# Router work of two token chunks moved into the end of the aggregation rounds

## The chip, the cores and the metric

The kernel runs on one core of a Trainium2 chip. The metric is the time of one launch on the device in microseconds, lower is better. Three runs of the kernel before gave 542.68 us in the median (541.19 to 543.19).

## The reference

Two layers over 3125 rows of 256 float32 values:

```
x = x + gnn(layernorm(x))     # h = xn @ W.T;  out[i] = sum over edges (i, j) of h[j] / sqrt(deg_i deg_j)
x = x + ffn(layernorm(x))     # 8 experts, top 2 of softmax(xn @ router_w.T), weights renormalised to sum 1
                              # expert: gelu(t @ w1 + b1) @ w2 + b2;  the ffn adds its own input too
```

There are 50000 directed edges (25000 drawn ones in both directions) and one loop at each row, and the index arrays are sorted by destination.

## The kernel before

The rows of x lie in SBUF as `X`, 25 tiles of 128 rows. PE is the matmul engine, DVE the vector engine, ACT the scalar engine, POOL GpSimd and SP the queue that issues most DMAs. Every engine has a program of its own, written out in order, and the engines are held to each other by semaphores alone; an engine that waits holds all that stands behind in its program.

**The first part** (to 308 us) ends in the aggregation round, a hardware loop over `R` rounds (here R is 1). PE builds a count matrix tile by tile (L1445), ACT copies it, a DMA transposes it, and PE multiplies it with the features (L1427): 125 aggregates, five blocks `ab` of source tiles times 25 target tiles, each of 10 matmuls. DVE adds each aggregate to its tile of `X` (`accumulate`, L1089). Four PSUM banks hold aggregates, so PE can begin an aggregate once the one four before it is added. Steps t = 25 to 30 of the loop are a tail without counts. In steps 26 to 30 the last block is added, five tiles (a chunk) a step, and DVE takes `bn_stats` of each chunk when it is complete (L1115).

**The router part** (308 to 398 us) treats the 25 tiles as five chunks of five tiles:

- DVE makes means, variances and `rstd` of all 25 tiles at once (`layernorm_second`), with a square root on ACT (L792).
- ACT writes the normalised rows `xn2` (`normalise_chunk`, L800), PE transposes them (`turn_rows`, L1485), ACT copies the transposes (`copy_turned`, L809), PE multiplies with the router weights (`route`, L1493: 20 float32 matmuls of 8 columns per chunk).
- DVE subtracts the row maximum (`shift_logits`, L1126), ACT takes exponentials (L822), DVE normalises them and finds the two largest (`pick`, L1142 to L1169, 26 small instructions one behind the other). PE counts the ranks of the rows at each expert (`rank`, L1501 to L1504), DVE turns them into row numbers (`place`, L1174 to L1181).
- ACT and DVE split the rows into two float16 parts (`first_rows` L817, `second_rows` L1133), and POOL scatters them with ten indirect DMAs a chunk (L701), 50 in all. A chunk's ten wait for its row parts and its places.
- Beside that the expert weights are scaled by powers of two (`weight_powers`, `spread_powers`, with a matmul on PE between them, L1513) and split (`first_parts` L829 on ACT, `second_parts` L1188 on DVE).
- Small tables (iotas, ones, a triangle matrix) are written by POOL after the round, since they lie in memory that the round uses (`arena`). DVE and PE wait for all 13 of them.

**The expert part** (from 400 us) loads the scattered rows and runs 56 tiles of two expert matmuls. It begins when all 50 scatters have landed.

Of the kernel before, what the change touches and what calls it, by code (L numbers as in the profile page):

```python
# [17 lines left out]
I32 = mybir.dt.int32  # L18
# [8 lines left out]
def gnn_moe(nc, x, src, dst, W, router_w, w1, b1, w2, b2, out):  # L27
# [40 lines left out]
    with ctx:  # L68
# [150 lines left out]
        tri = moe(P, [P], F16)  # L219
        ones16 = moe(P, [P], F16)  # L220
        trif = moe(P, [P], F32)
        rev8 = moe(P, [BT, NE], F32)
        eoff = moe(P, [BT, NE], F32)
        elist = moe(P, [MT, NE], F32)
        tok2 = moe(P, [NT], I32)
        jtab = moe(P, [MT], F32)
        lane = moe(P, [1], F32)
        live = moe(P, [1], F32)
        dead = moe(P, [1], F32)
        logits = moe(P, [BT, NE], F32)  # L230
        probs = moe(P, [BT, NE], F32)
# [6 lines left out]
        carry = moe(P, [NE], F32)  # L238
        carry16 = moe(P, [2, NE], F16)
        m12 = moe(P, [4, BT], F32)  # L240
# [10 lines left out]
        xshift = moe(P, [NT], F32)  # L251
# [16 lines left out]

        padrow = sb("padrow", [1, TAB - EP], F32)
# [23 lines left out]
        lt3 = sb("lt3", [P, NT], F32)  # L293
        done = sb("done", [1, 1], F32)
# [67 lines left out]
        s_tabs = sem("expert_tables_ready")  # L362
        s_norm = sem("row_shifts_ready")
        s_n2 = sem("second_normalised_rows_ready")
# [59 lines left out]
        TABS = 13  # L424
# [18 lines left out]
        def turn_slot(c, q):  # L443
            return bank[q][:, c % 2 * D:(c % 2 + 1) * D]

        def logit_slot(c):
            return bank[7 - 2 * (c % 2)][:, c * MUL:(c + 1) * MUL]
# [141 lines left out]
        def _(pool):  # L589
# [63 lines left out]

            R = pool.value_load(roundsI[0:1, 0:1], min_val=1, max_val=MAXR)
# [11 lines left out]
            k = [0]  # L666

            def table(ins):
                k[0] += 1
                ins.then_inc(s_tabs, 1)  # L670

            def count_up(tile, pattern, mult, base=0):
                table(pool.iota(tile, pattern=pattern, base=base, channel_multiplier=mult,
                                allow_small_or_imprecise_dtypes=True))

            count_up(rev8[:], [[0, BT], [-1, NE]], 0, NE)
            count_up(eoff[:], [[0, BT], [REG, NE]], 0)
            count_up(tok2[:], [[2 * P, NT]], 2)
            table(pool.memset(trif[:], 1.0))
            table(pool.memset(ones16[:], 1.0))  # L680
            table(pool.memset(carry[:], 0.0))
            table(pool.memset(carry16[:], 0.0))
            table(pool.memset(rows16[:, :, :, 2 * D:ROW], 0.0))
            table(pool.memset(zrow[:], 0))
            count_up(lane[:], [[0, 1]], 1)
            pool.wait_ge(s_tabs, k[0])
            table(pool.affine_select(out=tri[:], in_=trif[:], compare_op=ALU.is_gt, fill=0.0, base=0,
                                     pattern=[[1, P]], channel_multiplier=-1))
            count_up(jtab[:], [[1, MT]], 0)
            count_up(elist[:], [[0, MT], [1, NE]], 0)  # L690
            assert k[0] == TABS
# [29 lines left out]
        def _(act):  # L721
# [53 lines left out]

            def copy_counts(r, t):
# [6 lines left out]

            act.wait_ge(s_rounds, 1)
# [6 lines left out]
            act.wait_ge(s_var, 2)  # L791
            act.activation(lt2[:], lt1[:], ACT.Sqrt).then_inc(s_std, 1)  # L792

            def normalise_chunk(c):
                for q in range(BT):
                    t = c * BT + q
                    if c >= 2:
                        act.wait_ge(s_tr2, t - 2 * BT + 1)
                        act.wait_ge(s_xlo, t - 2 * BT + 1)
                    act.activation(xn2[:, t % (2 * BT), :], X[:, t, :], ACT.Identity, bias=xshift[:, t:t + 1],  # L800
                                   scale=rstd[:, t:t + 1]).then_inc(s_n2, 1)

            def copy_turned(c):
                for q in range(BT):
                    t = c * BT + q
                    act.wait_ge(s_tr2, t + 1)
                    if c >= 2:
                        act.wait_ge(s_lg, c - 1)
                    act.activation(turned[c % 2][:, q, :, :], turn_slot(c, q).rearrange("p (k n) -> p k n", k=KD),  # L809
                                   ACT.Copy).then_inc(s_xT2, 1)  # L810
# [9 lines left out]
            def exponentials(c):  # L820
                act.wait_ge(s_ex, c + 1)
                act.activation(probs[:], logits[:], ACT.Exp).then_inc(s_exd, 1)  # L822
# [9 lines left out]
            act.wait_ge(s_norm, 1)  # L832
            normalise_chunk(0)
            copy_turned(0)
            act.wait_ge(s_n2, BT)
# [42 lines left out]
        def _(dve):  # L878
            dve.sem_inc(s_hc, HR)
            dve.sem_inc(s_aa, AF)  # L880
            count = [0]
# [117 lines left out]
            def layernorm_second(R):  # L999

                dve.wait_ge(s_stat, R * NT)
# [582 lines left out]
```

## Time and profile before

| | |
|---|---|
| profiled execution | 542.84 us, its span 541.1 us |
| median of three runs | 542.68 us |
| mean granted TensorE clock | 0.834 |
| PE, DVE, ACT, POOL busy | 72%, 73%, 50%, 32% of the span |
| last accumulate of the round ends | 308.74 us |
| first and last scatter begin | 331.47 and 397.35 us |
| first expert matmul begins | 403.49 us |

Times in the rows are microseconds from the start of the span. The rows of the timeline merge like instructions that follow each other (x5 is five of them), and in square brackets stands how long the engine was idle before, and what ended it. The granted clock (PEclk) is a share of the full 2.4 GHz: 1.00 is 2.4 GHz, 0.50 is 1.2 GHz.

### The profile page before, as it was taken

To read this page: it belongs to the slowest core of one execution; us is meant where nothing else is said; L and a number is where in the kernel's file an instruction comes from. 1 tells how busy PE (TensorE), PEld (TensorE's weight loads), DVE (VectorE), ACT (ScalarE), POOL (GpSimd) and SP (SyncE) were. 2 spreads that over 40 slices of the span, in tenths; PEclk is the share of its full clock that TensorE was granted. 3 is DMA by queue.
4 is the path that set the end of the run, shared out by engine and by line. 5 is a ranking of instruction groups with operands and counts; after the bars stand their busy time and mean duration, and the time that the engine had idled before them with its cause. 6 is when DMAs were issued, how large, how long until landed. Compare 5 with 4: busy or idle time off the path is not lost.

```text
span 541.1 us, 12569 instructions
## 1 busy us (share of the span) xinstructions
PE 389.9 (72%) x3866; PEld 327.1 (60%) x3866; DVE 396.5 (73%) x912; ACT 268.1 (50%) x684; POOL 175.7 (32%) x213
## 2 busy tenths in 40 slices
PE   2255899645799999999999788620019999999800
PEld 1153787434599999999998678520017777777600
DVE  3999966599788888888836748879905555555585
ACT  0699059546555555555510088660007667666500
POOL 4145026560000000000000103777732888655610
PEclk9999579856799999999999955555557999999955
DMA  6910000028756855755586031224335666776589
GB/s 207 376 65 30 2 2 0 1 64 189 143 124 89 157 101 122 130 134 117 86 227 197 1 99 42 98 99 157 120 77 94 131 140 141 148 131 138 175 281 353
DMA packets 149143, 67.46 MB, mean 125 GB/s; under 512 B 122762, under 2 KB 145232, under 8 KB 148956
## 3 DMA queue, kind: packets, MB, share of 16 engines
q1 hardware_dynamic: 139292, 52.53, 41.2%
q0 software_dynamic: 5760, 14.14, 8.1%
q10 hardware_dynamic: 4032, 0.03, 0.6%
q8 instruction: 34, 0.56, 0.4%
q14 instruction: 25, 0.20, 0.1%
HBM read 21.18 MB, written 18.76 MB: 74 GB/s over the span
## 4 chain that ended last, share of the span: by engine, by line
PE 56%; DVE 15%; issue 8%; DMA 7%; POOL 4%; SPq 4%; ACT 4%; POOLq 0%; ACTq 0%; DVEq 0%
PE bank L1427 25%; PE bank L1540 8%; PE bank L1552 7%; PE bank L1445 5%; POOL dispatched_rows L701 4%; PE bank L1413 4%; DMA arena<-arena 3%; SPq L554 3%; PE bank L1381 3%; DVE second L940 2%; DVE X L1338 1%; PE bank L1403 1%; ACT arena L780 1%; DMA arena<-expert_rows 1%; DMA expert_rows<-arena 1%
## 5 line engine op out<-in xcount | busy, mean ns | idle before, releaser
L1427 PE MATMUL bank<-arena 128*128 128x256 f16 x1250 | 149.9, 274 | 2.5 <-DMA arena<-arena 2.5
L780 ACT ACTIVATE arena<-bank 128x400 f16<-128x400 f32 x200 | 88.2, 507 | 82.9 <-PE bank L1445 75.5
L1427 PEld LDWEIGHTS bank<-arena 128*128 128x128 f16 x1250 | 118.6, 98 | 15.7 <-issue 2.7
L1540 PE MATMUL bank<-arena 128*128 128x128 f16 x672 | 62.4, 230 | 37.5 <-DMA arena<-dispatched_rows 34.4
L1089 DVE SCALAR_TENSOR_TENSOR X<-bank,rsdown,X 128x256 f32<-128x256 f32 x125 | 58.1, 481 | 31.5 <-PE bank L1427 31.5
L1540 PEld LDWEIGHTS bank<-arena 128*128 x672 | 49.6, 100 | 50.5 <-issue 40.3
L710 POOL DMA_INDIRECT expert_rows<-arena x56 | 57.3, 1022 | 45.1 <-DVE arena L1301 34.7
L1445 PE MATMUL bank<-second,arena 128*128 128x100 f16 x800 | 57.6, 223 | 16.5 <-DVE second L1080 11.6
L1292 DVE SCALAR_TENSOR_TENSOR arena<-arena 128x256 f16<-128x256 f32 x56 | 27.9, 499 | 55.3 <-ACT arena L867 51.9
L701 POOL DMA_INDIRECT dispatched_rows<-arena x50 | 51.9, 1038 | 34.8 <-DVE arena L1133 20.2
L1445 PEld LDWEIGHTS bank<-second,arena 128*128 128x128 f16 x800 | 49.8, 106 | 21.8 <-ACT arena L780 10.7
L663 POOL MEMSET done<- 1x1 f32 x1 | 0.1, 90 | 190.9 <-DVE X L1089 190.9
L1080 DVE TENSOR_TENSOR arena<-iotah,second 128x2048 f16<-128x2048 f16 x50 | 60.8, 1217 | 1.5 <-PE bank L1445 1.4
L862 ACT ACTIVATE arena<-bank,arena 128x128 f32<-128x128 f32 x112 | 45.2, 454 | 28.9 <-PE bank L1540 24.3
L1552 PE MATMUL bank<-arena 128*128 x336 | 48.8, 280 | 2.0 <-DVE arena L1292 1.4
L1080 DVE TENSOR_TENSOR second<-keytab,second 128x1600 f16<-128x1600 f16 x50 | 49.2, 985 | 0.0
L1552 PEld LDWEIGHTS bank<-arena 128*128 128x128 f16 x336 | 28.0, 98 | 14.4 <-issue 3.8
L1381 PE MATMUL bank<-second 128*64 128x50 f16 x416 | 24.8, 222 | 11.1 <-DVE second L940 10.4
L1381 PEld LDWEIGHTS bank<-second 128*64 128x64 f16 x416 | 22.1, 147 | 13.9 <-DVE second L940 13.6
L867 ACT ACTIVATE arena<-arena 128x256 f16<-128x256 f32 x56 | 28.4, 508 | 1.8
L1301 DVE SCALAR_TENSOR_TENSOR arena<-bank,arena 128x256 f32<-128x256 f32 x56 | 26.7, 478 | 3.4 <-issue 2.4
L940 DVE TENSOR_TENSOR second<-iotah,second 128x1024 f16<-128x1024 f16 (+1 forms) x52 | 28.7, 618 | 0.2 <-PE bank L1381 0.2
(287 smaller groups left out, 520.3 us busy)
## 6 DMA issues: line engine op xcount, KB each, us to landing
arena<-in_L_ffn_w SPq DMA_DIRECT2D x16, 256.0 KB, 5.6
second<-in_L_ffn_w SPq DMA_DIRECT2D x16, 256.0 KB, 3.9
second<-expert_rows SPq DMA_DIRECT2D x5, 640.0 KB, 8.7
arena<-expert_rows SPq DMA_DIRECT2D x5, 640.0 KB, 7.1
X<-in_x SPq DMA_DIRECT2D x4, 768.0 KB
out<-X SPq DMA_DIRECT2D x4, 640.0 KB
dispatched_rows<-arena SPq DMA_DIRECT2D x9, 130.0 KB
arena<-in_L_ffn_b SPq DMA_DIRECT2D x1, 1024.0 KB, 5.3
```

What stands on the lines that cost most here:

```text
L701: pool.indirect_dma_start(xs, bass.IndirectOffsetOnAxis(posI[:, t, w:w + 1], 0), rows16[:, c % RB, q, :].bitcast(I32), None, bounds_check= ...
L710: pool.indirect_dma_start(ybuf, bass.IndirectOffsetOnAxis(idxI[:, j:j + 1], 0), ysb[:, j % YR, :], None, bounds_check=2 * NP - 1, oob_is_e ...
L780: act.activation(CNT[:, t % 2, :].rearrange("p (a d) -> p a d", a=NT)[:, :, g * SD:(g + 1) * SD], bank[g % CB][:, 0:NT * SD].rearrange("p ...
L862: act.activation(hidf[:, j % 2, f * P:(f + 1) * P], bank[j % HB][:, f * P:(f + 1) * P], ACT.Gelu, bias=b1t[:, f, j:j + 1], scale=tab[:, 0, ...
L940: last = dve.tensor_tensor(hot[:, b % DR, :, :].rearrange("p w (c b) -> p w c b", b=2), iotah[:, 0:c].rearrange("p (c b) -> p c b", b=2).u ...
L1080: last = dve.tensor_tensor(hot[:, s, :, :].rearrange("p w (c b) -> p w c b", b=2), table.rearrange("p (c b) -> p c b", b=2).unsqueeze(1).t ...
L1089: dve.scalar_tensor_tensor(X[:, a, :], half_slot(n), rsdown[:, a:a + 1], X[:, a, :], ALU.mult, ALU.add).then_inc(s_aa, 1)
L1381: last = mm(bank[7][0:DL, 0:DH], srclows[:, b % DR, c, :], srchighs[:, b % DR, c, :], start=False, stop=False)
L1427: last = mm(half_slot(n), AT[:, d % (2 * BT), c * BT + q, :], H[:, s, d, :], start=(j == 0 and s == 0), stop=(j == BT - 1 and s == 1))
L1445: last = mm(bank[g % CB][:, 0:NT * SD].rearrange("p (a d) -> p a d", a=NT)[:, :, w * GROUP:(w + 1) * GROUP], hotlow[:, g // SPS, g % SPS * ...
L1540: last = mm(bank[j % HB][:, f * P:(f + 1) * P], wparts[:, bass.ds(expert[j], 1), 0, sw, k * D + f * P:k * D + (f + 1) * P].rearrange("p e ...
L1552: last = mm(bank[3 + j % 4][:, 0:D], hid[:, j % HB, sh, k * P:(k + 1) * P], wparts[:, bass.ds(expert[j], 1), 1, sw, k * D:(k + 1) * D].rea ...
```

## The change

**Chunks 0 and 1 are routed inside the loop's tail.** Behind the `bn_stats` of chunks 0 and 1 (steps 26 and 27) DVE computes their statistics and waits for a square root on ACT (`early_statistics`). ACT normalises the rows (`early_chunk`). PE transposes chunk 0 after step 28 (`early_turn`) and multiplies it with the router weights after step 29 (`early_route`); for chunk 1 it does both behind step 30, at the loop's end. DVE shifts the logits of chunk 0 ahead of the additions of step 30 (`early_shift`), and ACT takes their exponentials in the loop. The transposes of the early chunks take turns in two PSUM banks, the later ones in three; before it was five.

**Tables.** Those that the router needs first (eight) get memory of their own, outside `arena`, and POOL writes them ahead of the round. Four stay behind the round (`s_tabs`).

**Behind the loop.** DVE begins with `pick(0)`; `second_rows(0)` follows it. The statistics of the remaining 15 tiles stand behind `place(0)`. The powers of two move from ahead of chunk 0 to behind `place(1)`, with their matmul behind `rank(1)` on PE, ahead of `turn_rows(3)`. ACT takes the second square root behind `first_rows(0)` and `first_rows(1)`.

The core of the diff:

```diff
@@ POOL, ahead of the loop; the 13 tables behind it shrink to 4
+            count_up(rev8[:], [[0, BT], [-1, NE]], 0, NE)
...
+            pool.affine_select(out=tri[:], in_=zerosh[:], compare_op=ALU.is_ge, fill=1.0, base=0,
+                               pattern=[[-1, P]], channel_multiplier=1).then_inc(s_etabs, 1)
@@ ACT
+            def early_chunk(r, c):
+                at = slice(c * BT, (c + 1) * BT)
+                act.wait_ge(s_evar, r * EB + (c + 1))
+                act.activation(lt2[:, at], lt1[:, at], ACT.Sqrt).then_inc(s_estd, 1)
+                act.wait_ge(s_enorm, r * EB + (c + 1))
+                for t in range(c * BT, (c + 1) * BT):
+                    normalise_rows(t, s_en)
...
             with act.Fori(0, R) as r:
                 for t in range(NT):
                     copy_counts(r, t)
+                early_chunk(r, 0)
+                early_chunk(r, 1)
+                early_copies(r, 0)
+                act.wait_ge(s_eex, r + 2)
+                act.activation(probs[:], logits[:], ACT.Exp).then_inc(s_eexd, 1)
+                early_copies(r, 1)
...
             first_rows(0)
-            normalise_chunk(1)
-            copy_turned(1)
+            first_rows(1)
+            late_root()
             for c in range(NB):
-                exponentials(c)
-                if c + 1 < NB:
-                    act.wait_ge(s_n2, (c + 2) * BT)
+                if c < 2:
+                    if c == 0:
+                        exponentials(1)
+                else:
+                    exponentials(c)
+                if c >= 1 and c + 1 < NB:
+                    act.wait_ge(s_n2, (c + 2 - EB) * BT)
                     first_rows(c + 1)
                 if c + 2 < NB:
                     normalise_chunk(c + 2)
                     copy_turned(c + 2)
                 first_parts(c)
@@ DVE
+            def early_statistics(r, c):
...
+                at = slice(c * BT, (c + 1) * BT)
+                dve.wait_ge(s_stat, r * NT + (c + 1) * BT)
+                variances(at, chain).then_inc(s_evar, 1)
+                dve.wait_ge(s_estd, r * EB + (c + 1))
+                chain(dve.reciprocal(rstd[:, at], lt2[:, at]))
+                dve.scalar_tensor_tensor(xshift[:, at], mean[:, at], -1.0, rstd[:, at], ALU.mult, ALU.mult).then_inc(s_enorm, 1)
...
                 for t in range(NT, NT + SHIFT):
                     ab, c = chunk_at(t)
+                    if t == NT + SHIFT - 1:
+                        early_shift(r)
...
                         for q in range(BT):
                             dve.bn_stats(stats[:, c * BT + q, :], X[:, c * BT + q, :]).then_inc(s_stat, 1)
+                        if c < EB:
+                            early_statistics(r, c)
...
             for c in range(NB):
-                shift_logits(c)
-                second_rows(c)
+                if c:
+                    shift_logits(c)
+                    second_rows(c)
+                pick(c)
                 if c == 0:
-                    spread_powers()
-                pick(c)
+                    second_rows(c)
                 second_parts(LO[c])
                 place(c)
+                if c == 0:
+                    late_statistics(R)
+                if c == 1:
+                    weight_powers()
+                    spread_powers()
@@ PE
                 for t in range(NT + SHIFT):
                     step(r, t)
+                    if t == NT + SHIFT - 3:
+                        pe.wait_ge(s_cc, r * NS + (NS + CB))
+                        early_turn(r, 0)
+                    if t == NT + SHIFT - 2:
+                        early_route(r, 0)
+                early_turn(r, 1)
+                early_route(r, 1)
...
             for c in range(NB):
-                if c + 1 < NB:
+                if c == 2:
+                    pe.wait_ge(s_es, 1)
+                if c + 1 < NB and c + 1 >= EB:
                     route(c + 1)
                 rank(c)
+                if c == 1:
+                    pe.wait_ge(s_epow, 1)
+                    mm(bank[POWB][:, 256:256 + 8 * NE], ones[:], ediag[:].rearrange("p c e -> p (c e)"),
+                       start=True, stop=True).then_inc(s_espread, 1)
                 if c + 2 < NB:
                     turn_rows(c + 2)
```

`late_statistics` is the same chain of `variances`, root, reciprocal and shift over the 15 remaining tiles.

## Rows read from the trace of the kernel before

**Rows 1.** The chain of waits from 290 to 440 us, by engine and line

```profile
by line: issue 16.3%; POOL dispatched_rows L701 13.9%; PE bank L1427 12.2%; SPq L554 10.3%; PE bank L1540 4.2%; PE bank L1552 3.4%; PE bank L1485 3.3%; DMA dispatched_rows<-arena 3.2%; PE bank L1493 2.7%; DVE arena L1188 2.4%; SPq L476 2.1%
```

**Rows 2.** The timeline, POOL's dispatches (start us, duration us, engine, line, operation)

```profile
331.47 1.26 POOL L701 DMA_INDIRECT dispatched_rows<-arena  x1 [19.85 <-DVE arena L1133]
...
344.58 0.98 POOL L701 DMA_INDIRECT dispatched_rows<-arena  x1 [0.30 <-issue]
...
358.06 0.98 POOL L701 DMA_INDIRECT dispatched_rows<-arena  x1 [0.30 <-issue]
...
397.35 0.98 POOL L701 DMA_INDIRECT dispatched_rows<-arena  x1 [0.30 <-issue]
```

**Rows 3.** The chain of waits from 180 to 310 us (start us, us, what)

```profile
273.29 34.95 PE bank L1427 x320
```

**Rows 4.** The timeline, statistics at the round's end and behind it

```profile
286.95 1.73 DVE L1115 BATCH_NORM_STATS2 stats<-X 128x6 f32<-128x256 f32 x5
...
310.55 0.20 DVE L1003 TENSOR_TENSOR lt<-stats 128x25 f32<-128x25 f32 x1
...
310.90 0.76 DVE L1005 TENSOR_SCALAR mean<-lt 128x25 f32<-128x25 f32 x1
...
312.97 2.56 ACT L800 ACTIVATE arena<-X,arena,rstd 128x256 f32<-128x256 f32 x5 [0.60 <-DVE arena L1213]
```

**Rows 5.** The timeline, ACT's first exponentials

```profile
323.00 1.28 ACT L822 ACT_TABLE_LOAD   x1
...
324.30 0.24 ACT L822 ACTIVATE arena<-arena 128x40 f32<-128x40 f32 x1
```

**Rows 6.** The timeline, PE's transposes and router products, and a feature-stage transpose

```profile
313.62 2.65 PE L1485 MATMUL bank<-identf,arena 128*128 128x128 f32 x10 [1.52 <-ACT arena L800]
...
316.06 4.27 PE L1493 MATMUL bank<-rwT,xT 128*128 128x8 f32 x20
...
85.04 0.38 PE L1403 MATMUL bank<-identf,xn 128*128 128x128 f32 x2
```

**Rows 7.** Windows (start:end, length, busy of PE, PEld, DVE, ACT, POOL, PEclk, DMA)

```profile
96.00:100.00 4.00, 3.95 (x22) 2.96 (x22) 2.56 (x7) 3.80 (x11) 2.51 (x4) 1.00 0.00 0
...
313.00:314.00 1.00, 0.38 (x2) 0.29 (x2) 0.83 (x7) 1.00 (x3) 0.00 (x0) 0.73 0.90 221
```

**Rows 8.** The timeline, chunk 0 on DVE and its ranks on PE

```profile
320.73 1.76 DVE L1133 SCALAR_TENSOR_TENSOR arena<-arena 128x256 f16<-128x256 f32 x5
...
324.57 0.20 DVE L1142 TENSOR_REDUCE arena<-arena 128x5 f32<-128x40 f32 x1 [0.84 <-ACT arena L822]
...
328.06 0.18 DVE L1159 CAST arena<-arena 128x40 f16<-128x40 f32 x1
...
328.46 0.19 PE L1504 MATMUL bank<-arena 128*128 128x40 f16 x1
...
330.29 0.19 DVE L1181 TENSOR_REDUCE arena<-arena 128x5 int32<-128x40 f32 x1
```

**Rows 9.** The timeline, chunk 4 from normalised rows to router products

```profile
347.45 2.55 ACT L800 ACTIVATE arena<-X,arena,rstd 128x256 f32<-128x256 f32 x5
...
350.54 4.28 PE L1493 MATMUL bank<-rwT,xT 128*128 128x8 f32 x20
```

**Rows 10.** The timeline, the powers of two for the expert weights

```profile
313.30 0.28 DVE L1194 TENSOR_REDUCE etop<-bank 16x1 f32<-16x128 f32 x1
...
314.94 0.64 DVE L1203 TENSOR_SCALAR ediag<-identf,epow 16x16 f32<-16x16 f32 x4
...
322.50 0.69 PE L1513 MATMUL bank<-ediag,ones 16*128 16x64 f32 x2
```

**Rows 11.** The timeline, chunk 3's transposes, chunk 2's exponentials and last place

```profile
336.32 2.38 PE L1485 MATMUL bank<-identf,arena 128*128 128x128 f32 x10
...
341.46 0.22 ACT L822 ACTIVATE arena<-arena 128x40 f32<-128x40 f32 x1
...
349.58 0.18 DVE L1181 TENSOR_REDUCE arena<-arena 128x5 int32<-128x40 f32 x1
```

More of the change, by code:

```diff
@@ L663, in _ @@
             pool.memset(done[:], 0.0).then_inc(s_round_end, 1)
[L666 to L691, printed above, removed]
+            pool.memset(rows16[:, :, :, 2 * D:ROW], 0.0).then_inc(s_tabs, 1)
+            pool.memset(zrow[:], 0).then_inc(s_tabs, 1)
+            pool.iota(jtab[:], pattern=[[1, MT]], base=0, channel_multiplier=0,
+                      allow_small_or_imprecise_dtypes=True).then_inc(s_tabs, 1)
+            pool.iota(elist[:], pattern=[[0, MT], [1, NE]], base=0, channel_multiplier=0,
+                      allow_small_or_imprecise_dtypes=True).then_inc(s_tabs, 1)
             for c in range(NB):
@@ L774, in _, with normalise_rows, copy_turned_rows, early_copies @@
             feature_loop(act, copy_rows, copy_features)
+            def normalise_rows(t, ready):
+                act.activation(xn2[:, t % (2 * BT), :], X[:, t, :], ACT.Identity, bias=xshift[:, t:t + 1],
+                               scale=rstd[:, t:t + 1]).then_inc(ready, 1)
+            def copy_turned_rows(t, ready):
+                act.activation(turned[t // BT % 2][:, t % BT, :, :], turn_slot(t).rearrange("p (k n) -> p k n", k=KD),
+                               ACT.Copy).then_inc(ready, 1)
+            def early_chunk(r, c):
[5 more added lines that the diff above has]
+                    normalise_rows(t, s_en)
+            def early_copies(r, c):
+                for t in range(c * BT, (c + 1) * BT):
+                    act.wait_ge(s_etr, r * EARLY + (t + 1))
+                    copy_turned_rows(t, s_exT)
             def copy_counts(r, t):
@@ L788, in _, with late_root @@
                     copy_counts(r, t)
-            act.wait_ge(s_var, 2)
-            act.activation(lt2[:], lt1[:], ACT.Sqrt).then_inc(s_std, 1)
+                early_chunk(r, 0)
[4 more added lines that the diff above has]
+                early_copies(r, 1)
+            act.wait_ge(s_aa, R * AGR + AF)
+            act.wait_ge(s_tabs, 1)
+            act.wait_ge(s_en, R * EARLY)
+            def late_root():
+                act.wait_ge(s_var, 2)
+                act.activation(lt2[:, EARLY:NT], lt1[:, EARLY:NT], ACT.Sqrt).then_inc(s_std, 1)
+                act.wait_ge(s_norm, 1)
             def normalise_chunk(c):
@@ L796, in normalise_chunk @@
                     t = c * BT + q
[L797 to L801, printed above, removed]
+                    if t - 2 * BT >= EARLY:
+                        act.wait_ge(s_tr2, t - 2 * BT - EARLY + 1)
+                    act.wait_ge(s_xlo, t - 2 * BT + 1)
+                    normalise_rows(t, s_n2)
             def copy_turned(c):
@@ L805, in copy_turned @@
                     t = c * BT + q
[L806 to L810, printed above, removed]
+                    act.wait_ge(s_tr2, t - EARLY + 1)
+                    if c - 2 >= EB:
+                        act.wait_ge(s_lg, c - 1 - EB)
+                    copy_turned_rows(t, s_xT2)
             def first_rows(c):
@@ L1124, in shift_logits @@
                 lg = logit_slot(c).rearrange("p (q e) -> p q e", e=NE)
-                dve.wait_ge(s_lg, c + 1)
+                if c < EB:
+                    dve.wait_ge(s_elg, R * EB)
+                else:
+                    dve.wait_ge(s_lg, c + 1 - EB)
                 link(dve.tensor_reduce(m12[:, 0, :], lg, AXX, ALU.max))
@@ L1138, in pick @@
                 at = slice(c * BT, (c + 1) * BT)
-                dve.wait_ge(s_exd, c + 1)
+                if c == 0:
+                    dve.wait_ge(s_eexd, R + 1)
+                    dve.wait_ge(s_tabs, 1)
+                else:
+                    dve.wait_ge(s_exd, c)
                 if c >= RB:
@@ L1460, in step, with turn_tile, route_tile, early_turn @@
                         aggregate(r, *chunk, q)
+            def turn_tile(t, ready):
+                for k in range(KD):
+                    last = pe.transpose(turn_slot(t)[:, k * P:(k + 1) * P], xn2[:, t % (2 * BT), k * P:(k + 1) * P], identf[:])
+                last.then_inc(ready, 1)
+            def route_tile(t):
+                c, q = t // BT, t % BT
+                for k in range(KD):
+                    last = mm(logit_slot(c)[:, q * NE:(q + 1) * NE], turned[c % 2][:, q, k, :], rwT[:, k, :],
+                              start=(k == 0), stop=(k == KD - 1))
+                return last
+            def early_turn(r, c):
+                for t in range(c * BT, (c + 1) * BT):
+                    pe.wait_ge(s_en, r * EARLY + (t + 1))
+                    if t >= 2:
+                        pe.wait_ge(s_exT, r * EARLY + (t - 1))
+                    turn_tile(t, s_etr)
+            def early_route(r, c):
+                for t in range(c * BT, (c + 1) * BT):
+                    pe.wait_ge(s_exT, r * EARLY + (t + 1))
+                    last = route_tile(t)
+                last.then_inc(s_elg, 1)
             pe.wait_ge(s_hc, NT + HR)
```

154 lines of the change are left out of this document (90 added, 64 removed).

## The prediction

> **What bounds the kernel now.** I read the chain of waits first, then the timeline around its pieces, then windows for the clock. The chain says that the router part is not bound by arithmetic. Between 290 and 440 us POOL's scatters and the issue gaps between them are its two largest pieces [rows 1]. The timeline shows why: 50 scatters, the first at 331.47, the last at 397.35 us, chunk 1's first at 344.58 and chunk 2's at 358.06, each 0.3 us behind the one before [rows 2]. So POOL, once started, never runs dry; places of chunk 1 are ready 6.0 us and those of chunk 2 8.3 us ahead of their turn (chunk 2's last place ends at 349.76 [rows 11]). From chunk 2's first scatter to the end of the last it is 358.06 to 398.33, 40.3 us, and the expert part follows. The change is thus worth what it does to the time at which POOL gets each chunk: first to the start, and then only as far as the later chunks keep up. Ahead of it PE alone sets the pace: 32 aggregates in 34.95 us, 1.09 each, the last ending at 308.24 [rows 3].
>
> **Part by part: what goes into the round's tail.** This is new work in front of the last aggregate.
>
> DVE's statistics. The `bn_stats` of chunk 0 ends at 288.68. The chain from L1003 to ACT's first normalised row takes 310.55 to 312.97, 2.4 us; in it L1005 took 0.76 where its neighbours take 0.20, beside POOL's iotas, so I take 1.9. The square root needs a table load: the loop also contains the exponentials, so whichever set the pass began with, one load must stand in front of the root in the loop, and a load takes 1.28 us [rows 5]. DVE is held 3.2 us, to 291.9, then adds (0.5) to 292.4. With four banks PE would have wanted that addition at 286.4 + 4 x 1.09 = 290.8: PE stalls 1.6 us. Chunk 1 needs no load; DVE comes to it late by what is left of its backlog, and I take 0.4. Stall 2.0; bounds 0.6 (the load hidden) and 5.1 (both chains, 3.2 and 1.9, fully exposed) [rows 4].
>
> PE's transposes of chunk 0. Ten take 2.65 us when ACT feeds them, 1.2 at the pace of the feature stage (0.38 for two with their latency of 0.27, so 0.11 apart) [rows 6]. ACT copies them with 0.38 each, and only after normalising chunk 1 (2.56 us [rows 4]), done about 1 us after PE gets there: 2.4, bounds 1.2 and 2.65.
>
> PE's router products of chunk 0. 20 took 4.27 us [rows 6], behind the fall of the clock from 1.00 to 0.50 [rows 7]. In the tail the clock is 1.00; the float32 transposes then go at half the spacing, so I take half, 2.2; bounds 2.1 and 4.3.
>
> The last aggregate comes 2.0 + 2.4 + 2.2 = 6.6 us later, at 314.8. `early_shift` (0.5) fits in the time that DVE waits for aggregates; the exponentials with their load (1.5) run beside step 30's 5.5 us.
>
> **Chunk 0 behind the round.** Accumulate 0.5, `bn_stats` 1.8, the two masks 0.35: 317.45. Then `pick` and `place`, 324.57 to 330.48, 5.9, and `second_rows` 1.76 [rows 8]: 325.1. PE has transposed and routed chunk 1 by then (1.6 + 2.2 from 314.8; at half clock 6.9, to 321.7, still about when the picked experts arrive, 3.7 into `pick`), and ACT's row parts and POOL's memsets are done too. POOL begins 1.0 us behind its last release, as before (330.48 to 331.47): 326.1, that is 5.4 us earlier. The tables written ahead of the round cost nothing: POOL has nothing else there that the round waits for; bound 0 to 1.
>
> **Chunk 1.** `late_statistics` 1.9 plus a table load 1.3 (the exponentials of the loop have displaced the root) plus 0.15: 328.45. Shift 0.45: 328.9. Exponentials with their second load 1.5: 330.4. ACT can only now normalise chunk 2, since that stands behind chunk 1's exponentials. For chunk 4 it is 7.4 us from the first normalised row to the end of the router products, 347.45 to 354.82 [rows 9], for chunk 2 0.7 more, because the fourth and fifth transposes wait for copies (three banks): 338.5. `rank(1)` stands behind these products on PE: 0.4 (328.24 to 328.65 [rows 8]), then `place(1)`, 5 small instructions, 0.9: 339.8. POOL would want it at 326.1 + 13.1 = 339.2, and gets it, with the 1.0 of a start from idle, at 340.8. Before 344.58: 3.8 of the 5.4 are left.
>
> **Chunk 2.** Now the powers of two are in line. `weight_powers` 2.3 (313.30 to 315.58), a hand-over of 0.1 and PE's matmul 0.7 [rows 10]: 342.9. Behind it PE transposes chunk 3, and ACT copies that and makes four weight parts before it comes to chunk 2's exponentials: from the same transposes to those exponentials it was 336.32 to 341.46, 5.1; from there to the last place 341.46 to 349.76, 8.3 [rows 11]: 356.3. POOL wants it at 340.8 + 13.5 = 354.3, and starts at 357.3. Before 358.06: 0.8 is left. Chunks 3 and 4 come in steps of about 11 to 12 us against POOL's 13.3 and keep up.
>
> **The sum.** Profiled execution 542.84 - 0.8 = 542.0; the median of the runs shown, 542.68, is 0.2 from the profiled one, so I forecast 542.0. The gain of an early start is eaten because two things grow that stand ahead of chunk 2: the round's tail (6.6) and the chain with two more table loads and the powers of two in it, for which POOL's old slack of 8.3 us paid.
>
> Where a page speaks against the change. A load occupies ACT from 323.00 to 324.28, and the exponentials start at 324.30, right behind [rows 5]. The Trainium skill (ScalarE: Activation LUTs, "What ACT_TABLE_LOAD costs") counts a drain of 1.38 us beside it, 2.66 a switch. By it three exposed switches would cost 4.1 us more, and the estimate would be 546.1. By that rule, the trace disagrees: the activation follows 0.02 us behind the load, and no drain shows there.
>
> **The rivals.**
> (a) Forecast as above: POOL runs dry before chunks 1 and 2. 0.42; its own range 539.5 to 545.
> (b) POOL stays fed and the whole 5.4 us arrive: 537.4. It needs chunk 1's place 1.6 and chunk 2's 3.0 us sooner than reckoned. For it: the root's load hidden (1.3), transposes at 1.2 (1.2), a few overlaps in the chain. Against it: ACT's order, in which four weight parts stand ahead of chunk 2's exponentials. 0.24, part of it half-way, near 539.
> (c) Slower: the clock. It stood at 1.00 in the feature stage under float32 transposes and products, and fell within 313 to 314, 5 us after the last aggregate, under idling and the first transposes [rows 7]. If the sparse products between steps 29 and 30 let it fall, they cost 2.1 more and the last five aggregates go at half speed, 5 x 1.09 = 5.5 more: 549.6. It decides if the granted clock is 0.50 at the start of step 30. Against it: 2 to 4 us of thin work are framed by dense work. 0.14. The Trainium skill (TensorE: Matmul & The Clock Gate, Part 1) says that activity releases the throttle, and that speaks for this rival, if 8-column products are little activity; no row shows them at the full clock.
> (d) Slower without the clock: stalls nearer to their bound (up to 3.1 more, DVE's chains exposed) and products at the row's 4.3 (2.1 more): 545.5 to 547. 0.13, with 0.03 beside it for 546 by a costlier table switch.
> (e) The early work does not get early, because PE and DVE wait for each other in the tail, and POOL starts as before: 542.8. 0.04.
>
> **How the numbers follow.** Faster by over 0.5% means under 540.0, slower over 545.4; that is what a measurement here tells from none. Faster: (b) and 0.04 of (a), 0.28. Slower: (c), (d) and the switch, 0.30. Same: the rest, 0.42. Range 538.0 to 547.5: it leaves out the full (b) and the full (c), a tenth each.
>
> **What would show it.** The last aggregate ends near 315, with a gap of 1.6 us in L1427 behind chunk 0's statistics. Four or five table loads around the router where there was one. First scatter near 326, chunk 1's near 341, chunk 2's near 357, with POOL idle before both and never again. Wrong if POOL has no gap before chunk 2 (then b), if the clock falls before the last aggregate (c), or if the last aggregate comes after 318 (d).

## The result, and the profile after

The changed kernel took 539.32 us in the median of 20 runs (538.23 to 544.00), the kernel before on the same chip 542.79 (20 runs, 541.19 to 545.72). The ratio is 0.9935, 95% interval 0.9917 to 0.9952: 3.5 us faster. The range held. The forecast's own value, 542.0, missed by 2.7, and "faster by over 0.5%" had been given 0.28.

The profiled execution of after took 540.77 us, its span 538.9. Its `bn_stats` of chunk 0, where the changed part begins, began 0.8 us later than before (287.73, before 286.95 [rows 4]). Ahead of it only POOL's tables and one table load at the loop's head (102.49) are new, and in the profiles of the experiments it begins anywhere from 285.76 to 287.55. So the marks below count from there.

| us from the start of chunk 0's `bn_stats` | before | after | difference | forecast |
|---|---|---|---|---|
| `bn_stats` of the last chunk begins | 21.83 | 27.19 | +5.36 | +6.6 |
| first scatter begins | 44.52 | 37.92 | -6.60 | -5.4 |
| chunk 1's first scatter | 57.63 | 51.06 | -6.57 | -3.8 |
| chunk 2's first scatter | 71.11 | 67.44 | -3.67 | -0.8 |
| last scatter | 110.40 | 106.46 | -3.94 | -0.8 |
| from the last scatter to the span's end | 143.75 | 144.71 | +0.96 | 0 |

The span's difference, -2.2, is 0.78 (later start) - 3.94 + 0.96. The marks of the router part give 3.9, the medians 3.5; the first and the last term lie outside the router part, and among the profiles of the experiments the last one goes from 143.27 to 145.28; what moves it by that much is open (three longer ones, near 148, are taken up below).

The timeline of the kernel after (start us, duration us, engine, line, operation; in brackets idle time before, and its releaser):

```profile
274.84 1.28 ACT L796 ACT_TABLE_LOAD   x1
285.81 12.84 PE L1511 MATMUL bank<-arena 128*128 128x256 f16 x111
287.73 1.73 DVE L1189 BATCH_NORM_STATS2 stats<-X 128x6 f32<-128x256 f32 x5
290.53 0.21 ACT L796 ACTIVATE lt<-lt 128x5 f32<-128x5 f32 x1 [14.41 <-DVE lt L1049]
...
298.49 0.60 PE L1548 MATMUL bank<-identf,arena 128*128 128x128 f32 x4
...
301.13 5.62 PE L1511 MATMUL bank<-arena 128*128 128x256 f16 x50
306.59 2.30 PE L1554 MATMUL bank<-rwT,xT 128*128 128x8 f32 x20
...
314.92 1.73 DVE L1189 BATCH_NORM_STATS2 stats<-X 128x6 f32<-128x256 f32 x5
...
320.11 1.28 ACT L834 ACT_TABLE_LOAD   x1
325.65 1.05 POOL L710 DMA_INDIRECT dispatched_rows<-arena  x1 [9.13 <-DVE arena L1262]
325.69 0.22 ACT L834 ACTIVATE lt<-lt 128x15 f32<-128x15 f32 x1 [4.29 <-DVE lt L1049]
327.01 1.28 ACT L863 ACT_TABLE_LOAD   x1 [1.10 <-DVE logits L1204]
332.29 4.28 PE L1554 MATMUL bank<-rwT,xT 128*128 128x8 f32 x20
337.47 0.18 DVE L1262 TENSOR_REDUCE arena<-arena 128x5 int32<-128x40 f32 x1
338.79 0.98 POOL L710 DMA_INDIRECT dispatched_rows<-arena  x1 [0.31 <-issue]
346.18 0.20 DVE L1223 TENSOR_REDUCE m<-probs 128x5 f32<-128x40 f32 x1 [2.74 <-ACT probs L863]
355.17 0.98 POOL L710 DMA_INDIRECT dispatched_rows<-arena  x1 [3.80 <-DVE arena L1210]
...
394.19 1.02 POOL L710 DMA_INDIRECT dispatched_rows<-arena  x1 [0.30 <-issue]
```

Four things are to be seen. The load of the root's table (L796) stands at 274.84, 14.4 us ahead of its activation, and PE's aggregates run on through both statistics without a gap that breaks the row (12.84 us, 111 records). The router products of chunk 0 take 2.30 us inside the tail, those of chunk 2 take 4.28. The load ahead of the second root (L834, 320.11) is done 4.3 us before its data come, but the one ahead of the exponentials (L863, 327.01) begins only when the logits are there. And POOL waits at one place, not at two: chunk 1's first scatter follows 0.31 us behind chunk 0's last, chunk 2's stands 3.80 us idle (before, 0.30 at both [rows 2]).

Windows of the kernel after (start:end, length, busy of PE, PEld, DVE, ACT, POOL, granted clock, DMA share, GB/s):

```profile
306.00:309.00 3.00, 3.00 (x30) 2.92 (x29) 2.36 (x8) 0.00 (x0) 0.00 (x0) 1.00 0.00 0
...
316.00:317.00 1.00, 0.88 (x9) 0.91 (x9) 0.86 (x4) 0.72 (x3) 0.51 (x1) 1.00 0.00 0
332.00:336.00 4.00, 4.00 (x22) 4.00 (x20) 1.55 (x12) 3.85 (x11) 2.99 (x4) 0.50 0.27 100
```

The clock is granted in full (2.4 GHz) through the sparse products in the tail, so rival (c) did not happen; it stands at the lower level (1.2 GHz) in chunk 2's products. In the kernel before it fell behind the round too [rows 7].

### The profile page after: what moved, and what is told of

Read it like the earlier page. It is cut to its first block, busy times and chain, and to the rows that moved or that the text cites. A ratio compares the mean times of both kernels' runs of the same rounds, so it can differ in the third digit from the quotient of the medians.

```text
span 538.9 us, 12620 instructions
## 1 busy us (share of the span) xinstructions
PE 385.4 (72%) x3866; PEld 322.5 (60%) x3866; DVE 397.9 (74%) x930; ACT 273.9 (51%) x690; POOL 176.4 (33%) x212
## 4 chain that ended last, share of the span: by engine, by line
PE 50%; DVE 20%; issue 8%; DMA 7%; SPq 6%; POOL 3%; ACT 3%; DVEq 0%; POOLq 0%; ACTq 0%
PE bank L1511 24%; PE bank L1529 6%; PE bank L1651 5%; PE bank L1663 4%; SPq L569 4%; PE bank L1497 4%; DMA arena<-arena 3%; PE bank L1465 3%; DVE second L982 3%; POOL dispatched_rows L710 2%; DVE X L1422 1%; PE bank L1487 1%; DMA arena<-dispatched_rows 1%; SPq L491 1%; PE bank L1554 1%
## 5 line engine op out<-in xcount | busy, mean ns | idle before, releaser
L1511 PE MATMUL bank<-arena 128*128 128x256 f16 x1250 | 151.6, 275 | 2.2 <-DMA arena<-arena 2.0
L719 POOL DMA_INDIRECT expert_rows<-arena x56 | 58.7, 1048 | 44.3 <-DVE arena L1385 35.1
L1529 PE MATMUL bank<-second,arena 128*128 128x100 f16 x800 | 59.4, 228 | 15.4 <-DVE second L1152 10.9
L1529 PEld LDWEIGHTS bank<-second,arena 128*128 128x128 f16 x800 | 51.5, 108 | 20.9 <-ACT arena L810 9.7
L1663 PE MATMUL bank<-arena 128*128 x336 | 47.5, 275 | 4.1 <-DVE arena L1376 3.4
L667 POOL TENSOR_TENSOR X<-X,second 128x256 f32 x25 | 18.1, 725 | 31.9 <-ACT second L781 31.6
```

The costliest lines, as they stand in the source:

```text
L719: pool.indirect_dma_start(ybuf, bass.IndirectOffsetOnAxis(idxI[:, j:j + 1], 0), ysb[:, j % YR, :], None, bounds_check=2 * NP - 1, oob_is_e ...
L1511: last = mm(half_slot(n), AT[:, d % (2 * BT), c * BT + q, :], H[:, s, d, :], start=(j == 0 and s == 0), stop=(j == BT - 1 and s == 1))
L1529: last = mm(bank[g % CB][:, 0:NT * SD].rearrange("p (a d) -> p a d", a=NT)[:, :, w * GROUP:(w + 1) * GROUP], hotlow[:, g // SPS, g % SPS * ...
L1663: last = mm(bank[3 + j % 4][:, 0:D], hid[:, j % HB, sh, k * P:(k + 1) * P], wparts[:, bass.ds(expert[j], 1), 1, sw, k * D:(k + 1) * D].rea ...
```

## The experiments

The theory after the result, A: every step of the forecast's chain is there, the later stretches about as long as reckoned, and the miss of 2.9 us at chunk 2 is two table loads that ran ahead of their waits. Its rivals: the end is set by something else (POOL's earlier start, the tables, or nothing in the chain of chunk 2), and the agreement of the sum is chance; each experiment's expectation says what they would give there. Marks are given as above, from the start of chunk 0's `bn_stats`. Not all kernels ran on the same chip, so each ratio is to the kernel before on the same chip. Line numbers in an experiment's rows are that kernel's own, a few off from those of after.

**Both loads behind their waits.** In ACT's instruction order, as the traces have it, a load stands at once ahead of its activation. Where there is one wait, it is on the activation, and the load runs ahead of it; where there are two, one is an instruction of its own ahead of the load (in after at 326.96, ahead of the load at 327.01). So a second wait puts the load behind the data:

```diff
@@ early_chunk
                 act.wait_ge(s_evar, r * EB + (c + 1))
+                if c == 0:
+                    act.wait_ge(s_evar, r * EB + (c + 1))
@@ late_root
+                act.wait_ge(s_rounds, 1)
                 act.wait_ge(s_var, 2)
```

> The changed kernel with one more, always satisfied, wait ahead of the first early square root and of the late one, so that the table load of each carries the wait and runs behind it instead of ahead of it. Theory A (the forecast was too slow because two of the three new table loads ran hidden ahead of their waits; the time follows the moment at which POOL gets chunk 2): the stall in the round's tail grows from 0.3 to about 1.6 us, the late statistics by 1.3, chunk 2's first scatter comes 2.6 us later and the time is 539.3 + 2.6 = 541.9 us. Rival B (the time follows the first scatter alone): only the tail's load counts, 540.6. Rival C (the loads cost nothing, the forecast missed elsewhere): 539.3.

Measured: 541.83 us (12 runs, 541.01 to 543.49), ratio 0.9957 (0.9937 to 0.9978). The timeline of this kernel:

```profile
290.23 1.28 ACT L798 ACT_TABLE_LOAD   x1 [15.75 <-DVE lt L1052]
291.53 0.21 ACT L798 ACTIVATE lt<-lt 128x5 f32<-128x5 f32 x1
292.64 7.00 PE L1514 MATMUL bank<-arena 128*128 128x256 f16 x60 [1.45 <-DVE X L1164]
...
326.71 1.28 ACT L837 ACT_TABLE_LOAD   x1 [5.62 <-DVE lt L1052]
340.87 0.98 POOL L710 DMA_INDIRECT dispatched_rows<-arena  x1 [1.35 <-DVE arena L1265]
357.29 0.98 POOL L710 DMA_INDIRECT dispatched_rows<-arena  x1 [3.56 <-DVE arena L1213]
```

Both loads now stand behind DVE's data. PE has the gap of the forecast (1.45 us where it said 1.6), POOL runs dry before chunk 1 too, and chunk 2's first scatter is at 69.90, 2.46 later than in after: two loads of 1.28 are 2.56. The marks now lie near those of the forecast: first scatter 39.25 (forecast 39.12), chunk 1's 53.48 (53.8), chunk 2's 69.90 (70.3), last 108.93 (109.6). With its one wrong premise made true, the forecast's chain is what runs. That the time is 0.2 from the forecast's 542.0 is in part luck: this chip's kernel before took 543.79, 1.0 more than the one beside after, and the ratios of after and of this kernel, whose intervals overlap, differ by 0.0022, 1.2 us. The 2.46 us rest on the marks.

**The third load hidden as well.** The wait `s_norm` stood ahead of the exponentials of chunk 1, which don't need it:

```diff
@@ late_root
-                act.wait_ge(s_norm, 1)
@@ ACT, behind the loop
                         exponentials(1)
+                        act.wait_ge(s_norm, 1)
```

> The changed kernel with ACT's wait for the row shifts moved from ahead of chunk 1's exponentials to behind them, so that the third table load has no wait and runs while ACT is idle. Theory A: chunk 1's exponentials, chunk 2's normalised rows, rank(1), place(1) and chunk 2's places all come 1.3 us earlier, POOL's gap before chunk 2 shrinks from 3.5 to 2.2 us, the first scatter stays at 38.4 us behind the last addition of chunk 0, and the time is 538.0. Rival B: the first scatter does not move, so 539.3.

Measured: 537.64 us (7 runs, 536.86 to 541.20), ratio 0.9871 (0.9834 to 0.9908). The timeline:

```profile
324.22 1.28 ACT L862 ACT_TABLE_LOAD   x1
325.52 0.24 ACT L862 ACTIVATE probs<-logits 128x40 f32<-128x40 f32 x1
```

The load follows the root at once, and chunk 2's first scatter is at 66.14, 1.30 earlier, the last one at 105.13, 1.33 earlier. That is the whole load. The medians, not against one and the same kernel before, differ by 1.7 us from after's, the ratios by 0.0064, 3.5 us, with intervals that nearly touch; the runs say that it is faster than after, the marks by how much.

**Chunk 2's exponentials ahead of the weight parts.**

```diff
@@ ACT, in the loop over chunks
-                else:
+                elif c > 2:
                     exponentials(c)
...
                     copy_turned(c + 2)
+                if c == 1:
+                    exponentials(2)
                 first_parts(c)
```

> The changed kernel with ACT's exponentials of chunk 2 ahead of the four weight parts of step 1 instead of behind them. Theory A: pick(2) starts when DVE has finished second_rows(2), 2.6 us earlier; POOL's gap before chunk 2 all but goes (3.5 to 0.9 us), the time is 536.7. Rival B: 539.3. Rival D (DVE's second weight parts, which need ACT's four, come late and take the gain back): between 537.5 and 539.3.

Measured: 536.49 us (6 runs, 534.93 to 540.26), ratio 0.9862 (0.9818 to 0.9907). Chunk 2's first scatter is at 64.85 (-2.59), the last at 103.54 (-2.92), POOL's idle time before chunk 2 fell from 3.80 to 0.81. So the four weight parts (2.54 us) stood in line, as the forecast had said of ACT's order.

**POOL's first scatter held back.**

```diff
@@ POOL
             for c in range(NB):
+                if c == 0:
+                    pool.wait_ge(s_ex, 1)
                 pool.wait_ge(s_xhi, (c + 1) * BT)
```

> The changed kernel with POOL's first scatter held until chunk 1's logits are shifted, about 2.3 us later; nothing else is touched. Theory A: POOL idles 3.5 us before chunk 2 anyway, so the wait only shortens that gap, and the time stays at 539.3 (within 0.4). Rival B: the first scatter decides, 541.6.

Measured: 539.30 us (10 runs, 537.77 to 544.54), ratio 0.9927 (0.9892 to 0.9963). The first scatter begins 2.06 later (39.98), chunk 2's and the last at 67.26 and 106.29, where after has 67.44 and 106.46. These two microseconds of POOL's early start are worth nothing: POOL idles less before chunk 2 instead (1.47, where it was 3.80). In after the chain of chunk 2 sets the gain. By its idle time the start has some 3.5 us to spare and no more, an estimate from 3.80 less the usual 0.30; the rest of the 6.6 us was not tried.

**The early tables alone, on the kernel before.** Eight router tables get memory of their own and are written ahead of the round; nothing else is changed.

```diff
-        tri = moe(P, [P], F16)
...
+        tri = sb("tri", [P, P], F16)
...
-        TABS = 13
+        TABS = 4
+        ETABS = 8
```

> The kernel before with one part of the change alone: the router's eight tables in own memory, written ahead of the round. Theory: they free about 0.5 us of the statistics chain (DVE's L1005 and its neighbours ran into POOL's iotas), POOL is the bound behind the first scatter, so the time is 0.5 us under the kernel before, 542.3 against 542.8. Rival: PE's and DVE's wait for all 13 tables held more than that, 541 to 541.5.

Measured: 543.47 us (12 runs, 542.73 to 544.57) against 543.60, ratio 0.9996 (0.9977 to 1.0015). The first scatter came 0.38 earlier, chunk 2's 0.25, the last 0.14. The tables alone are no source of the gain. The early products don't read them; the picking does. In after `pick(0)` begins at 317.08, 2.04 behind POOL's first memset after the round (315.04), and before the change POOL's work there took 2.7 us (308.90 to 311.62), so with the tables behind the round `pick(0)` would have waited some 0.7 us; that is an estimate from these rows.

**Chunk 0's router work behind step 30, not in the tail.** What does the tail give at all, if it holds up the last aggregate by 5.36?

```diff
@@ PE
-                    if t == NT + SHIFT - 3:
-                        pe.wait_ge(s_cc, r * NS + (NS + CB))
-                        early_turn(r, 0)
-                    if t == NT + SHIFT - 2:
-                        early_route(r, 0)
+                pe.wait_ge(s_cc, r * NS + (NS + CB))
+                early_turn(r, 0)
+                early_route(r, 0)
@@ DVE: early_shift(r) likewise behind the steps
```

> The changed kernel with the transposes and router products of chunk 0 (and DVE's shift of its logits) moved from between steps 28 to 30 to behind step 30; the statistics and normalised rows of both chunks stay in the round. Theory A (what PE does in front of the last aggregates delays the whole chain by its full length, 2.6 + 2.2 us): the last aggregate comes 4.8 us earlier, chunk 0's pick starts at 4.9 instead of 2.7 us behind it, so everything behind comes 2.5 us earlier and the time is 536.8. Rival E (the same work has to be done ahead of chunk 0's pick anyway, so the place makes no difference): 539.3.

Measured: 537.54 us (10 runs, 535.71 to 541.80), ratio 0.9897 (0.9867 to 0.9927). The last `bn_stats` begins 4.80 earlier, the first scatter 1.94, chunk 2's 1.87, the last 1.88, less than the 2.5 expected. The timeline shows where the rest went:

```profile
309.60 2.30 PE L1553 MATMUL bank<-rwT,xT 128*128 128x8 f32 x20
311.75 0.74 PE L1547 MATMUL bank<-identf,arena 128*128 128x128 f32 x4
313.05 1.89 PE L1547 MATMUL bank<-identf,arena 128*128 128x128 f32 x6 [0.56 <-ACT xn L790]
314.73 4.28 PE L1553 MATMUL bank<-rwT,xn 128*128 128x8 f32 x20
```

Chunk 0's products still run at the full clock, chunk 1's now at the lower one, 4.28 instead of 2.30 (in after they ended at 318.66 at the full clock). PE comes to the ranks of chunk 0 only behind them, and DVE's `place(0)` starts 0.28 later after the start of `pick(0)` than in after. The other 0.3 is that `pick(0)` begins 5.24 us behind the start of the last addition, where 4.9 was reckoned. It does not help this kernel that PE works in the tail: its transposes and products take about as long behind it (2.16 and 2.30 against 2.64 and 2.15), and in the tail they hold up the last chunk's aggregates. What is left as the source of the gain are the early statistics and normalised rows and the new order behind the loop; no run parts these two.

**All three together.** The edits of the third load, of chunk 2's exponentials and of the last experiment.

> The changed kernel with three edits together: the third table load ahead of its wait, chunk 2's exponentials ahead of the weight parts, chunk 0's PE work behind step 30. Theory A: the first scatter comes 2.5 us earlier, chunk 2's places 6.4 us earlier, so that POOL never runs dry and becomes the bound again; the gain is then 2.5 (first scatter) + 3.5 (the gap), 533.4 us. If the parts do not add (a new chain appears): 535 to 537.

Measured: 538.12 us (6 runs, 533.62 to 539.50), ratio 0.9872 (0.9826 to 0.9918). The marks did what they should: chunk 2's first scatter at 62.37 (-5.07), 26.65 us behind the first, where before, with POOL always fed, it was 26.59; so POOL waits for nothing any more, and the last scatter is 5.02 earlier. But the rest, from the last scatter to the end, was 148.08, where after has 144.71, and the six runs fall apart: 533.62 and 534.59, then 537.65 to 539.50. The router part was as expected, and 3 to 4 us went somewhere behind it. The end of this kernel's timeline:

```profile
504.27 9.98 DVE L1417 SCALAR_TENSOR_TENSOR X<-second,arena,X 128x256 f32<-128x256 f32 x25
505.19 1.21 POOL L719 DMA_INDIRECT expert_rows<-arena  x1 [0.30 <-issue]
506.70 8.41 POOL L719 DMA_INDIRECT expert_rows<-arena  x1 [0.30 <-issue]
516.37 4.26 SPq L591 DMA_DIRECT2D arena<-expert_rows  x5
520.47 2.07 DVE L1423 SCALAR_TENSOR_TENSOR X<-arena,X 128x256 f32<-128x256 f32 x5 [6.21 <-DMA arena<-expert_rows]
```

POOL's last scatter of expert rows takes 8.41 us where its neighbours take 1.0 to 1.2. It begins 2.43 us into DVE's closing chain (25 multiply-adds back to back) and ends 0.86 us behind it. The second half of the rows can be loaded only then, and DVE stands 6.21 us. The profile of the third-load kernel shows the same row, 8.41 us, beside the same chain of 25 in 9.98 us, and that execution was its slowest (541.20). In the other kernels' profiles some multiply-adds had to wait for a late load, and the last scatter took 0.97 to 1.28. In after the chain is 5 and 20 with 0.64 between them; in two kernels the row is not even broken, first that of chunk 2's exponentials, then that of the held first scatter:

```profile
506.95 10.04 DVE L1418 SCALAR_TENSOR_TENSOR X<-second,arena,X 128x256 f32<-128x256 f32 x25 [0.54 <-DMA second<-expert_rows]
508.60 1.28 POOL L719 DMA_INDIRECT expert_rows<-arena  x1 [0.30 <-issue]
...
508.68 10.19 DVE L1418 SCALAR_TENSOR_TENSOR X<-second,arena,X 128x256 f32<-128x256 f32 x25
511.11 1.28 POOL L721 DMA_INDIRECT expert_rows<-arena  x1 [0.31 <-issue]
```

By the trace's single instructions the one delay in these two chains, 0.06 and 0.21 us, stands behind the tenth multiply-add, 4.0 us in. The scatters had ended 2.93 and 3.71 us in, so they passed while the chain still ran without a pause, the second one begun 2.43 us in like the long ones.

**The last scatter let go first.** DVE waits between the first 5 and the other 20 of its chain until POOL has issued its last scatter:

```diff
@@ POOL, behind the last scatter
+            pool.memset(padrow[0:1, 0:1], PADVAL).then_inc(s_gone, 1)
@@ DVE, in the closing chain
                 dve.wait_ge(s_low[c], 16)
+                if c == 1:
+                    dve.wait_ge(s_gone, 1)
```

> The three changes together, and VectorE's closing chain (25 multiply-adds of the lower expert rows, 9.98 us without a gap in the profile of all three) held behind its first 5 until GpSimd has issued its last scatter of expert rows (a memset behind the scatter raises the semaphore). Theory H, a gap-free VectorE chain holds a GpSimd scatter: in the profile of all three the last scatter started at 506.70, 2.43 us into the chain, and took 8.41 us instead of 0.98, until 0.9 us behind the chain's end, so the loads of the upper rows were issued at 516.37 and VectorE stood 6.21 us. With the wait the last scatter takes 0.98 to 1.28, is gone at about 507.8, the upper rows' loads are issued 1.3 later, VectorE waits 1.4 us between its first 5 and the other 20 and begins the upper chain near 516.3 rather than 520.5: 4.2 us less, 533.9 steadily, no run above 537. Rival Q, the long scatter is a full descriptor queue or a slow transfer and has nothing to do with VectorE: the scatter keeps its 8.4 us in those runs where it had it, VectorE now waits for it in the middle of the lower chain (some 8 us), and the time is 538 to 546. Rival N, the long row is an artefact of the profile: no change, 538.1.

> The three changes together once more, beside the version with the wait, on the same chip. Theory H: two groups of runs again, near 534 where a load landed late enough to break VectorE's chain and near 538.5 where the chain ran without a gap (four of six were of the second group before), median 534 to 538.5. Its profile shows a last scatter of over 8 us if and only if VectorE's chain of the lower rows is one group of 25 with 9.98 us. Rival Q: the length of the scatter goes with nothing on VectorE.

> The kernel before with that same wait alone (VectorE's last 20 multiply-adds of the lower rows behind GpSimd's last scatter). In its profile the last scatter (515.20, 0.97 us) fell beside a chain that pauses for loads by itself, so the wait removes nothing in most runs: theory H expects 543.6, as before, within 0.5, and none of the single runs of 546.6 to 548.7 that were seen in 5 of 21 and in 1 of 21. Rival Q expects those single runs to stay.

Measured, all on one chip:

| kernel | us, median (lowest to highest) | runs | ratio |
|---|---|---|---|
| all three, with the wait | 533.89 (532.36 to 534.84) | 6 | 0.9811 (0.9785 to 0.9837) |
| all three, again | 536.54 (533.19 to 539.38) | 6 | 0.9853 (0.9817 to 0.9889) |
| before, with the wait | 543.08 (542.35 to 544.13) | 12 | 0.9985 (0.9966 to 1.0004) |
| before | 543.49 (542.75 to 547.11) | 17 | |

The end of the timeline of all three with the wait:

```profile
504.88 2.06 DVE L1421 SCALAR_TENSOR_TENSOR X<-second,arena,X 128x256 f32<-128x256 f32 x5
507.31 0.98 POOL L720 DMA_INDIRECT expert_rows<-arena  x1 [0.30 <-issue]
508.28 0.09 POOL L728 MEMSET padrow<- 1x1 f32 x1
508.47 8.00 DVE L1421 SCALAR_TENSOR_TENSOR X<-second,arena,X 128x256 f32<-128x256 f32 x20 [1.53 <-POOL padrow L728]
512.64 4.36 SPq L592 DMA_DIRECT2D arena<-expert_rows  x5
516.87 2.07 DVE L1427 SCALAR_TENSOR_TENSOR X<-arena,X 128x256 f32<-128x256 f32 x5 [0.40 <-DMA arena<-expert_rows]
```

And of all three again, without it:

```profile
505.02 9.97 DVE L1417 SCALAR_TENSOR_TENSOR X<-second,arena,X 128x256 f32<-128x256 f32 x25
507.45 8.40 POOL L719 DMA_INDIRECT expert_rows<-arena  x1 [0.30 <-issue]
521.39 10.14 DVE L1423 SCALAR_TENSOR_TENSOR X<-arena,X 128x256 f32<-128x256 f32 x25 [6.39 <-DMA arena<-expert_rows]
```

A pause of 1.53 us put into DVE's chain gives back a scatter of 0.98 us, the upper chain begins 4.5 us earlier, and the rest from the last dispatch to the end is 143.80 against 148.35. So the long scatter hangs on DVE's chain: a wait of DVE takes it away. No run above 537 is left of six, where three of six lay above it without the wait; the intervals of the two ratios overlap, and no run of the lower group was profiled, so that the long scatter is what parts the two groups is likely and not shown. In the kernel before, 3 of 17 runs on this chip lay above 546, with the wait none of 12. With 3 in 29 that comes by chance about one time in five, and the profile of the kernel before shows a last scatter of 0.97 us; for its upper runs, and for the two of after above 543, the cause stays open. The kernel with all four edits is the fastest here: 9.6 us under the kernel before.

## Why the prediction was right in its range and wrong in its value

- **What bounds the kernel**: right. POOL's scatters and the time at which it gets each chunk set the end; chunk 2 is where it runs dry (3.80 us idle, the forecast had 3.0 behind 1.6 before chunk 1), and behind it POOL is fed. The last scatter kept its distance from chunk 2's first, 39.02 us in after, to within 0.4 us in every kernel.
- **Stall in the tail, 2.0**: wrong, the first failed step. It put a table load of 1.28 behind DVE's variances, "one load must stand in front of the root in the loop". It does, but ahead of the wait, in 14 us of idle time of ACT. PE never stood long enough for the timeline to break its row; its slips come to 0.57 in all (5.36 less the two insertions below). The lower bound of 0.6 was the case that came, and the forecast gave it no weight in the value.
- **Transposes 2.4 and products 2.2**: right within 0.3. From the first transpose to the next aggregate it was 2.64 (298.49 to 301.13), for the products 2.15 (306.59 to 308.74). With the 0.57 they make 5.36, not 6.6. The choice of half of the 4.27 [rows 6] on the ground of the clock was right: 2.30 at the full clock, 4.28 at the lower.
- **Chunk 0**: 326.1 forecast, 325.65 measured, which looks closer than it is, since the whole kernel lay 0.78 later: at the marks the first scatter came 1.2 sooner than forecast, and that is the tail's 1.24. From the last `bn_stats` to the first scatter it took 10.73 (before 22.69).
- **Late statistics, 1.9 + 1.3 + 0.15**: wrong, the second failed step, for the same reason. From 324.57 to 326.40 it took 1.83, 1.52 less than the 3.35; the load had run at 320.11. The exponentials' load behind it (327.01) was exposed as forecast; the one in the loop (301.73, its activation at 309.41) cost nothing, as forecast too.
- **From chunk 1's exponentials to chunk 2's scatter**: right. Normalise 2.55, products until 336.57, `place(1)` until 337.65, powers 2.5, their matmul 0.68, transposes, weight parts, exponentials at 345.92, last place at 354.28. The forecast's stretch from the exponentials of chunk 1 to the last place of chunk 2 was 25.9 (330.4 to 356.3), the trace's 25.74 (328.54 to 354.28).
- **The miss**: 1.24 in the tail and 1.52 in the late statistics are 2.8 of the 2.9 us at chunk 2, nearly all of it the two loads. Putting them behind their waits cost 2.46 us at chunk 2.
- **Rival (b)** named what decided, "the root's load hidden (1.3)", but reckoned it once where it stood twice, and put little on it. Half-way to its 537.4 is where the time lies. **(c)** and **(d)** are refuted by the clock and by PE's slips of 0.57 in all; **(e)** by the first scatter.

The costlier switch did not show either. The experiment with two more loads in line lost 2.46 us, 1.23 for each. The Trainium skill (ScalarE: Activation LUTs, "What ACT_TABLE_LOAD costs") counts 2.66 us for a switch; two would have been 5.3, and the trace disagrees: the root follows at 291.53, 0.02 behind the end of its load.

[rows 5] could not settle it: it shows no idle time ahead of the load at 323.00 and none behind it, which fits either place. Another place in the trace of the kernel before could have. There the first activation has one wait, for PE, and its load does not stand behind it:

```profile
1.21 1.28 ACT L728 ACT_TABLE_LOAD   x1 [1.21 <-PEq L1573]
15.77 0.60 ACT L728 ACTIVATE WT<-bank 128x512 f32<-128x512 f32 x1 [13.28 <-PE bank L1368]
```

The question to ask of each new load is which wait stands on it, and the answer decides 1.3 us.

## What to carry to other kernels

A table load cost nothing here where it ran ahead of the wait in idle time of ACT, and 1.28 us on the path where a wait stood ahead of it; one wait ahead of the activation, or an unrelated wait moved behind it, made the difference. When an early start of one queue is bought, look for the next chunk's chain: here 6.6 us of it were worth 3.9, because the chain behind chunk 1 had no slack left, and three short moves on that chain and ahead of it brought the last scatter 5.0 us forward, more than the change itself. And if runs of one kernel fall into two groups, compare a profile of each from the end backwards: the difference may sit far from the edit.

## What the runs showed of the hardware

- DVE's multiply-adds with two tensors in SBUF, 25 of them with no gap between, held a scatter that POOL had started 2.43 us in: 8.41, 8.41 and 8.40 us in three profiles instead of 0.98, until 0.86 behind the chain. A wait of DVE during the scatter let it through (0.98). It is not the only thing that does: in two kernels the scatter passed in 1.28 beside multiply-adds without a pause, the only delay of the chain (0.06 and 0.21 us) coming behind it; what decides there is open. The scatter that began 0.92 into the held chains passed in 1.21. The Trainium skill (SBUF — State Buffer, "Who interferes with whom") says that an instruction of DVE with two inputs in SBUF contends with a GpSimd one that reads SBUF, and infers for `tensor_tensor` that it does not stall the generation of descriptors. The 8.4 us agree with the first if the scatter's reading of its row numbers is what waits, which no run here tells apart; they show that a DMA issue of POOL can be held by such a chain.
- 20 float32 products of 8 columns take 2.30 us at the full clock and 4.28 at the lower one, and the sparse work in the tail, 2.6 and 2.3 us of it between dense aggregates, did not lower the clock.
